# Chunked selective scan with routing: the gates of the last two chunks made in the steps that scan them, and carries copied in pairs

## What was changed

The gates of chunks 14 and 15 are no longer made in "mix". A new job "early" runs in the two steps that scan these chunks, in the slots in which "prep" would make its input products: it loads the normalized rows again (into `xn` for chunk 14, `rnt` for chunk 15), streams W_skip through the `win` buffers, uses the pair banks and `hv`, and leaves the gates in `x` (chunk 14) or `dx` (chunk 15). "mix" of these chunks multiplies by them. "skip" is the job of the gates of the other chunks, and "front" that of the shared signals.

The copy of the last column of each state is made once for two slots, after the scan of the slot behind the pair; the layout of `carry` follows from which of the three buffers of `h` hold the pair. The moments of the routing's output (L946 through `moments(o, ...)`) are taken one slot later, behind the last sum of z.

The diff, without most unchanged lines:

```diff
@@ -95,7 +95,16 @@
     ahead = {"norm": i + 3, "prep": i + 2, "scan": i, "gate": i - 1, "mix": i - 2, "route": i - 3}
-    return tuple(job for job, chunk in ahead.items() if 0 <= chunk < CHUNKS)
+    now = [job for job, chunk in ahead.items() if 0 <= chunk < CHUNKS]
+    if "gate" in now and i - 1 >= CHUNKS - 2:
+        now.remove("gate")
+    if "mix" in now and i - 2 < CHUNKS - 2:
+        now.append("skip")
+    if CHUNKS - 2 <= i < CHUNKS:
+        now.append("early")
+    if "prep" in now or "early" in now:
+        now.append("front")
+    return tuple(now)
@@ -167,7 +176,7 @@
         h, hc = sb("h", P, 3, 2, SPAN), sb("hc", P, 3, 2, SPAN)
-        carry = sb("carry", P, N, ET)
+        carry = sb("carry", P, N // 2, 2, ET)
         y_out = sb("y_out", P, SB, QE)
@@ -205,7 +214,7 @@
         ut_turned = signal("ut_turned", "scan", 2 * before(TURNED_SLOTS, SLOTS))
-        carry_saved = signal("carry_saved", "scan", SLOTS)
+        carry_saved = signal("carry_saved", "scan", SLOTS // 2)
         hc_ready, hc_read = signal("hc_ready", "scan", SLOTS), signal("hc_read", "scan", SLOTS)
@@ -222,11 +231,12 @@
         rnt_stored = loads_of("rnt_stored", "norm", 1)
-        win_loaded = [loads_of(f"win_loaded{k}", "prep", 2) for k in range(2)]
-        in_done, xin_ready = signal("in_done", "prep", ET), signal("xin_ready", "prep", PAIRS)
+        early_loaded = loads_of("early_loaded", "early", 1)
+        win_loaded = [loads_of(f"win_loaded{k}", "front", 2) for k in range(2)]
+        in_done, xin_ready = signal("in_done", "front", ET), signal("xin_ready", "front", PAIRS)
         conv_done = signal("conv_done", "prep", ET)
         tail_ready, edge_ready = signal("tail_ready", "prep", PAIRS), signal("edge_ready", "prep", 1)
-        th_ready, x_ready = signal("th_ready", "prep", PAIRS), signal("x_ready", "prep", PAIRS)
+        th_ready, x_ready = signal("th_ready", "prep", PAIRS), signal("x_ready", "front", PAIRS)
         lbc_done, lbc_ready = signal("lbc_done", "prep", 1), signal("lbc_ready", "prep", 1)
@@ -236,10 +246,10 @@
         x_stored = [loads_of(f"x_stored{k}", "prep", 2) for k in range(2)]
-        wskip_loaded = [loads_of(f"wskip_loaded{k}", "mix", 2) for k in range(2)]
+        wskip_loaded = [loads_of(f"wskip_loaded{k}", "skip", 2) for k in range(2)]
         acc_loaded = [loads_of(f"acc_loaded{k}", "mix", 2) for k in range(2)]
-        skip_done, thg_ready = signal("skip_done", "mix", PAIRS), signal("thg_ready", "mix", PAIRS)
-        gate_ready = signal("gate_ready", "mix", PAIRS)
+        skip_done, thg_ready = signal("skip_done", "skip", PAIRS), signal("thg_ready", "skip", PAIRS)
+        gate_ready = signal("gate_ready", "skip", PAIRS)
         y_turned, ys_ready = signal("y_turned", "mix", PAIRS), signal("ys_ready", "mix", PAIRS)
@@ -330,6 +340,13 @@
+        def early_rnt(chunk):
+
+            return rnt[:] if chunk % 2 else xn[:].rearrange("p b d -> p (b d)").rearrange("p (k t) -> p k t", k=KD)
+
+        def early_gate(chunk):
+            return dx if chunk % 2 else x
+
         def per_block(ap):
@@ -421,15 +438,16 @@
                 def load_win(t, p):
-                    if not (0 <= t < len(jobs) and "prep" in jobs[t]):
-                        return
+                    if not (0 <= t < len(jobs) and "front" in jobs[t]):
+                        return
+                    source = w_in_tiles if "prep" in jobs[t] else w_skip_tiles
                     if v := due(sp, in_done, t, 2 * p - 2):
                         sp.wait_ge(in_done.sem, v)
-                    sp.dma_start(win[:, p % 2], w_in_tiles[:, :, p * QE:(p + 1) * QE]).then_inc(
+                    sp.dma_start(win[:, p % 2], source[:, :, p * QE:(p + 1) * QE]).then_inc(
                         win_loaded[p % 2].sem, 16)
...
                 def load_wskip(t, p):
-                    if not (0 <= t < len(jobs) and "mix" in jobs[t]):
+                    if not (0 <= t < len(jobs) and "skip" in jobs[t]):
                         return
@@ -507,6 +525,17 @@
                                 sp.dma_start(rnt_gate[:], rnt_dram[(i - 1) % NORMED]).then_inc(gate_rnt_loaded.sem, 16)
+                            if "early" in jobs_now and s == -14:
+                                if v := due(sp, rn_turned, t, 2):
+                                    sp.wait_ge(rn_turned.sem, v)
+                                if v := due(sp, rnt_stored, t, 1):
+                                    sp.wait_ge(rnt_stored.sem, v)
+                                if v := due(sp, early_loaded, t, 0):
+                                    sp.wait_ge(early_loaded.sem, v)
+                                for read in (in_done, ):
+                                    if v := due(sp, read, t - 1, read.per):
+                                        sp.wait_ge(read.sem, v)
+                                sp.dma_start(early_rnt(i), rnt_dram[i % NORMED]).then_inc(early_loaded.sem, 16)
                             if "mix" in jobs_now and s == 20:
@@ -804,6 +833,16 @@
                                     last.then_inc(rnt_ready.sem, 1)
+                            if "early" in jobs_now:
+                                for p in range(PAIRS):
+                                    if s == TAPPED[p]:
+                                        if v := due(act, in_done, t, 2 * p + 2):
+                                            act.wait_ge(in_done.sem, v)
+                                        if v := due(act, x_ready, t, p - 1):
+                                            act.wait_ge(x_ready.sem, v)
+                                        nc.scalar.activation(hv[:, p % 2].rearrange("p e t -> p (e t)"),
+                                                             pair_bank(p)[:], ACT.Tanh,
+                                                             scale=0.5).then_inc(xin_ready.sem, 1)
                             if "prep" in jobs_now:
@@ -857,7 +896,7 @@
                                                          ACT.Copy).then_inc(bc_ready.sem, 1)
-                            if "mix" in jobs_now:
+                            if "skip" in jobs_now:
                                 for p in range(PAIRS):
@@ -869,6 +908,7 @@
                                                              scale=0.5).then_inc(thg_ready.sem, 1)
+                            if "mix" in jobs_now:
                                 if s == 27:
@@ -953,7 +993,7 @@
                         dve.wait_ge(hc_ready.sem, v)
-                    if v := due(dve, carry_saved, t, s - 1):
+                    if v := due(dve, carry_saved, t, (s - 1) // 2):
                         dve.wait_ge(carry_saved.sem, v)
@@ -967,25 +1007,33 @@
                             first, second = second, first
-                        start = 0.0 if stage % STAGES_PER_BATCH == 0 else carry[:, n, et:et + 1]
+                        start = 0.0 if stage % STAGES_PER_BATCH == 0 else carry[:, n // 2, carry_place(number - 2 * SLOTS), et:et + 1]
                         nc.vector.tensor_tensor_scan(h[:, number % 3, q], first, second, start, ALU.mult,
...
-                def save_carry(t, s):
+                def carry_place(number):
+
+                    return number % 2 ^ (number // 2 * 2 % 3 == 2)
+
+                def save_carries(t, s):
+
                     if not (now := slot_of(t, s)):
...
                     _, quarter, n, _, number = place(t, s)
-                    if v := due(dve, scan_done, t, 2 * (s + 1)):
+                    if v := due(dve, scan_done, t, 2 * (s + 2)):
                         dve.wait_ge(scan_done.sem, v)
-                    copied(carry[:, n, 2 * quarter:2 * quarter + 2],
-                           h[:, number % 3, :, SPAN - 1]).then_inc(carry_saved.sem, 1)
+                    first = number % 3
+                    both = h[:, 0:3:2] if first == 2 else h[:, first:first + 2]
+                    copied(carry[:, n // 2, :, 2 * quarter:2 * quarter + 2],
+                           both[:, :, :, SPAN - 1]).then_inc(carry_saved.sem, 1)
...
                             scan(step, slot)
-                        save_carry(step, slot - 1)
+                        if slot % 2 == 0:
+                            save_carries(step, slot - 2)
                         for t, s in at(step, slot):
@@ -994,6 +1042,19 @@
                                 moments(xn, mvx, var_x)
+                            if "early" in jobs_now:
+                                for p in range(PAIRS):
+                                    if s == TAPPED[p] + 4:
+                                        if v := due(dve, xin_ready, t, p + 1):
+                                            dve.wait_ge(xin_ready.sem, v)
+                                        for read in (dx_ready, lbc_done, *x_stored, *dx_stored):
+                                            if v := due(dve, read, t - 1, read.per):
+                                                dve.wait_ge(read.sem, v)
```

(35 more changed lines are left out.)

## What the kernel has to compute

```python
def step(h, inp):                      # state h: (batch, E=1024, N=16), 2048 steps
    d_l, B_l, C_l, x_l = inp
    h = h * jnp.exp(d_l[:, :, None] * A) + (d_l * x_l)[:, :, None] * B_l[:, None, :]
    return (h, jnp.einsum('ben,bn->be', h, C_l))

def mamba(resid):
    rn = rms_norm(resid) * norm_w
    skip, x_in = rn @ W_skip, rn @ W_in            # 512 -> 1024
    x = silu(conv4(x_in) + conv_b)
    delta = softplus(x @ W_delta_1 @ W_delta_2 + b_delta_2)
    y = scan(step, delta, x @ W_B, x @ W_C, x)
    return resid + ((y + x * W_D) * silu(skip)) @ W_out

def ffn(x):                            # 64 experts, the best 8
    w = top8(softmax(x @ router_weight.T + router_bias))
    return x * sum(w) + w @ expert_bias[top8]

x = x + layernorm(mamba(layernorm(x)))
x = x + layernorm(ffn(layernorm(x)))
```

## The kernel as it stood

| what | value |
|---|---|
| time, median of 3 runs (lowest to highest) | 2221.14 us (2216.73 to 2223.62) |
| the profiled execution | 2224.15 us, span 2222.4 us |
| TensorE matmul (PE) busy | 1895.3 us, 85% |
| GpSimd (POOL) busy | 1859.3 us, 84% |
| VectorE (DVE) busy | 1751.9 us, 79% |
| ScalarE (ACT) busy | 1715.9 us, 77% |
| products for the gates, L1328 PE | x1024, 246.9 us busy |
| weighing by C, L613 POOL | x512, 1204.5 us busy, 2364 ns each |
| mean granted clock of TensorE | 0.959 |

### Profiler output for the unedited kernel

The page is one execution under the profiler, slowest core; times in us unless marked ns, Lnnn a source line. Parts: engine busy times, 40 slices in busy tenths (PEclk is TensorE's granted clock), DMA queues, the critical chain, the costliest instruction groups (busy, mean ns, idle before and its releaser), DMA issues. The chain is left out here.

```text
span 2222.4 us, 35976 instructions
## 1 busy us (share of the span) xinstructions
PE 1895.3 (85%) x12005; PEld 1586.4 (71%) x12005; DVE 1751.9 (79%) x2785; ACT 1715.9 (77%) x3404; POOL 1859.3 (84%) x1256
## 2 busy tenths in 40 slices
PE   4677777998989898998889899898889888888783
PEld 4566666878777776878778786877778776767551
DVE  3487878898898888898888888889898888888422
ACT  3479797988889797988879796988879797888321
POOL 1389998898989898998989998998989899999312
PEclk9889898999999999999999999999999999999996
DMA  5656566675756575675747576665657466645310
GB/s 172 217 171 199 174 197 211 218 233 176 250 167 233 183 252 177 218 232 181 235 139 269 178 227 210 213 219 181 226 168 266 144 193 214 203 157 181 104 57 19
DMA packets 234675, 425.95 MB, mean 192 GB/s; under 512 B 18622, under 2 KB 134906, under 8 KB 234490
## 3 DMA queue, kind: packets, MB, share of 16 engines
q1 hardware_dynamic: 234490, 423.65, 58.5%
HBM read 339.18 MB, written 84.41 MB: 191 GB/s over the span
## 5 line engine op out<-in xcount | busy, mean ns | idle before, releaser
L613 POOL TENSOR_TENSOR hc<-h,c_all 128x1024 f32<-128x1024 f32 x512 | 1204.5, 2364 | 126.5 <-DVE h L971 113.7
L971 DVE TENSOR_TENSOR_SCAN h<-operand,carry,bank 128x512 f32<-128x512 f32 x528 | 658.1, 1272 | 148.2 <-PE bank L1143 119.3
L747 ACT ACTIVATE u_t<-dx_t,lbc 128x256 f32<-128x256 f32 x1408 | 632.1, 498 | 51.3 <-PE bank L1143 51.3
L1143 PE MATMUL bank<-ident,u_t 128*128 128x128 f32 x2816 | 445.8, 282 | 204.8 <-DVE h L971 201.6
L1148 PE MATMUL y_sum<-ident,hc 128*128 128x128 f32 x4096 | 598.8, 277 | 7.2 <-POOL hc L613 6.6
L1143 PEld LDWEIGHTS bank<-ident,u_t 128*128 128x128 f32 x2816 | 341.3, 145 | 340.7 <-issue 238.9
L1148 PEld LDWEIGHTS y_sum<-ident,hc 128*128 128x128 f32 x4096 | 489.0, 143 | 52.1 <-issue 36.7
L728 ACT ACTIVATE operand<-delta_q,neg_a 128x512 f32<-128x512 f32 x704 | 479.9, 711 | 0.0
L728 ACT ACTIVATE bank<-delta_q,neg_a 128x512 f32<-128x512 f32 x320 | 218.7, 683 | 231.8 <-DVE h L971 230.6
L597 POOL TENSOR_TENSOR operand<-dx_q,b_all 128x1024 f32<-128x1024 f32 x160 | 378.4, 2365 | 9.1 <-DMA b_all<-bc_dram 9.1
L971 DVE TENSOR_TENSOR_SCAN h<-bank,carry,operand 128x512 f32<-128x512 f32 x240 | 294.8, 1270 | 14.9 <-POOL operand L597 10.7
(11 more groups left out here) (119 smaller groups left out, 1898.4 us busy)
## 6 DMA issues: line engine op xcount, KB each, us to landing
c_all<-bc_dram SPq DMA_DIRECT2D x256, 512.0 KB, 4.4
b_all<-bc_dram SPq DMA_DIRECT2D x160, 256.0 KB, 5.5
win<-in_L_attn_W_in SPq DMA_DIRECT2D x64, 512.0 KB, 6.0
wskip<-in_L_attn_W_skip SPq DMA_DIRECT2D x64, 512.0 KB, 6.5
x_dram<-x SPq DMA_DIRECT2D x64, 256.0 KB, 6.2
delta_dram<-delta SPq DMA_DIRECT2D x32, 512.0 KB, 7.6
dx_dram<-dx SPq DMA_DIRECT2D x32, 512.0 KB, 5.4
delta_q<-delta_dram SPq DMA_DIRECT2D x32, 512.0 KB, 6.0
```

The costliest lines, as they stand in the source:

```text
L613: nc.gpsimd.tensor_tensor(hc[:, number % 3], h[:, number % 3], c_all[:, j % 2, s % 2:s % 2 + 1].to_broadcast([P, 2, SPAN]), ALU.mult).then ...
L747: last = nc.scalar.activation(u_t[:, j % 2, b], dx_t[:, k, b], ACT.Copy, scale=lbc[:, stage % 2, b, DELTA + n:DELTA + n + 1])
L971: nc.vector.tensor_tensor_scan(h[:, number % 3, q], first, second, start, ALU.mult, ALU.add).then_inc(scan_done.sem, 1)
L1143: last = transpose(bank[:, q, b * P:(b + 1) * P], u_t[:, j % 2, b, q * P:(q + 1) * P], ident[:])
```

## Forecast, written ahead of the run

GpSimd was taken to set the pace while chunks are scanned (busy 229.67 of 236 us, TensorE 209.36). Terms: 2221 - 9.5 (tail) - 3 (carries) + 4 (early gates) = 2212.5 us; predicted 2212, 2201 to 2224 in 8 of 10 cases.

## On the chip

The edit cost 1.3% of the run time.

The changed kernel takes 2244.88 us (2243.75 to 2252.67), and the kernel before took 2218.93 us in the same comparison: the ratio is 1.0126, with a 95% interval of 1.0091 to 1.016. It is slower by 26 us. The profiled execution has a span of 2242.0 us, 19.6 us more than before. The profiled execution of before took 2224.15 us and lies above all four that this comparison timed (2213.24 to 2223.62 us), so differences of a few microseconds between stretches of two traces need not come from the code.

What follows compares the result with a forecast made beforehand.

Steps and rivals of the forecast that it cites:

- the moved moments: Behind the scans: second moments come after z's last sum, so x1 moves about 0.7 us later; no cost named during scans.
- The early gates' price in the last two scan steps: Last two scan steps: gate products go where TensorE has some slack; 2 us lost per step, 4 us in all.
- The case named as the strongest against the forecast: Last two scan steps: TensorE full, each grows by nearly 14.8 us, total about 2229 us; no chance of its own given.
- The end of the kernel: Tail after the scans: removing the gates gains 8 and 5.5 us, less 4 us given back, leaving 9.5 us.
- 8 and 5.5 us earlier: Tail, last two chunks: without gates the output product starts near 2101, 8 us gained; in the next chunk 5.5 us.
- The clock took 5.4 us where 4 us were allowed: Tail: TensorE idles longer and restarts at the lower clock, giving back 4 us of the 13.5 us gained.
- The paired carries: All scan steps: halving the copies and the scans waiting right behind one saves 3 us.
- its 8.5 us: Whole kernel: the forecast gain, from 2221 to 2212.5 us.

## Looking back

### Why the prediction was wrong

- **The step that failed: the moved moments had no term in the scans.** The change takes the moments of the routing's output (1.5 us of VectorE in a step) one slot later, behind the last sum of z. The prediction gave this move from slot 8 to slot 9 of a step 0.7 us behind the scans, and nothing in the steps that scan. With this move alone the kernel took 2245.07 us against 2216.28 us, 29 us more; with the move alone taken out of the changed kernel it took 2219.61 us instead of 2244.88 us. This is the main cause of the 26 us by which the changed kernel is slower. The move adds no instruction. In slot 8 of a step with a preparation TensorE is behind with two groups of eight products of 1.89 us, VectorE has to wait for its u, and 1.5 us of moments fit in that wait. The second scan of slot 9 starts 7.99 us after the scans of slot 8 with the moments in between, with the moments gone, and with the moments cut to 64 of 512 columns. In slot 9 nothing hides them: the way from that scan to the next ones grew from 1.84 to 3.33 us in most of the ten steps with a preparation (3.68 us in one), in sum by 15 us, and the ten steps grew by 22.5 us. Cut to 64 columns at the new place, they cost 7 us instead of 29.
- **It could have been read from the trace before.** Right behind the old place of the moments the timeline showed a scan that still waited 0.32 us for TensorE (1639.58), and behind the new place scans that started with no wait (1641.42). Work ahead of a wait for another engine frees nothing when it leaves, and ahead of scans that wait for nothing its length is added. That VectorE stalls there and cannot go ahead with the moments of the next slot fits "PSUM — Partial Sum Buffer" in the Trainium skill (section Engine vs sequencer instructions), which calls the queues of ScalarE, VectorE and GpSimd strictly first in, first out: in the trace with the moments moved, VectorE stands idle for 1.29 us ahead of the scan, although the moments that come behind it had their input by 1649.08 (the last sum into o started at 1648.34 and took 0.74 us).
- **The clock has a small part.** TensorE waits longer for the late scans (3.12 us instead of 1.62 us in most of these steps), and the time at the lower clock in the steps 4 to 13 rose from 34 to 75 us. In slot 12, where a scan waits for TensorE, a step took 4.53 us at the full clock and about 6 us where the clock was lower; six of the ten steps took the long form before and nine with the moments moved, which is 5.5 us. Two extra products in each of these steps took the time at the lower clock back to 41 us and the kernel from 2245.07 to 2240.81 us, a difference that the spread of the runs does not set clear of zero. So some 5 us of the 29 hang on the clock.
- **The early gates' price in the last two scan steps was too low.** The prediction allowed 4 us for both steps. They grew from 211.5 to 223.2 us, and to 222.6 us with the moments put back, so 11 us; against the kernel with all gates in the mix steps (213.8 us) it is 9.4 us. TensorE got 19 us more of busy time there, and only 8 of them found idle places. The case named as the strongest against the forecast, a full TensorE in these steps, was right in its kind, but it is not what made the kernel slower: the shorter end pays for most of it, and with all gates made in the mix steps again the time stayed (2243.52 against 2244.88 us). Its 2229 us were also added up wrong: with 14.8 us for each of the two steps and the other terms kept, the sum is 2221 - 9.5 - 3 + 29.6 = 2238 us.
- **The end of the kernel gained, but 5.8 us and not 9.5 us.** The first output products of the last two chunks were to start 8 and 5.5 us earlier and came 7.5 and 4.5 us earlier, held by what the prediction named (the last y load waits in its queue behind x). The clock took 5.4 us where 4 us were allowed: the two stretches from an output product to the routing's last sum grew from 19.37 us each to 21.7 and 22.4 us, and the mean granted clock behind the scans fell from 0.84 to 0.70. At the very end 0.9 us more came from the moments behind z's sum. In all, by the traces, the moved moments cost 2.5 us here where 0.7 us were allowed: with them put back, the stretch behind the scans took 148.1 instead of 150.6 us, and the two output products came 7.9 and 5.3 us earlier than before, nearly the 8 and 5.5 us of the forecast.
- **The paired carries** were put at 3 us, and with a copy after each slot again the changed kernel took 2248.68 instead of 2244.88 us. That fits the term in size, but the intervals of the two ratios overlap (1.0136 to 1.0167 and 1.0091 to 1.016), so it is not shown.
- **The forecast would have missed its 8.5 us even without the moved moments.** With only the early gates and the paired carries the kernel took 2219.61 us against 2216.28 us, a ratio of 1.0017 (1.0005 to 1.0029): slower by 3 us. By medians the moved moments are +29 us alone and +25 us on top of the rest, the early gates with the shorter end +1 us, and the paired carries -4 us; the last two are inside the spread. How the early gates and the carries share the 3 us was not measured apart.

### What to carry to other kernels

An instruction has a price of its place, not only of its length. Before a group of work is moved by even one slot, look at the wait just behind its old place: if another engine sets when the next dependent instruction can start, the work was free there, and at the new place it may not be. A steady loop multiplies such a slip (here 1.5 us by ten steps, and the clock's share on top), while work moved out of the end is gained once.

### What the runs showed of the hardware

- Two 128x512 products in each of ten steps that change no result (about 1.7 us of TensorE each step) filled idle time of TensorE (3.12 us became 1.40 us in most steps) and took its time at the lower clock in these steps from 75 to 41 us. The kernel with the moved moments took 2240.81 instead of 2245.07 us, which is not clear of the spread.
- The same work took 4.53 us in steps with the full clock and about 6 us in others of one execution (slot 12), so a kernel that waits for TensorE in one short place can differ by several microseconds from execution to execution.
- Without the gates TensorE had less to do behind the scans and lost its clock: the two output products that opened each chunk took 2.08 us instead of 1.12 us, and 90 of 150.6 us ran at the lower level, against 51 of 156.4 us before (mean granted clock 0.70 and 0.84).
